# Where the context's keys and values are projected: in the opening rounds, or one batch in each round of the first stage

## What was changed

The projection of batch b's context moves to slot 1 of round b. It writes to the bank prep_ps, which the other preparations share, instead of the two score banks, and joins their chain of waits (prep_free). The two context loads stand later in the SP queue's order: behind the stack loads of batches 2 and 3. GpSimd adds the bias of the values batch by batch, five of them after the first stage's own loop.

```diff
-KV_AT = {-2: (8, 14), -1: (0, 2, 4, 10, 12, 14)}
+KV_SLOT = 1
...
-            load_ctx(0)
-
             def load_for_later(i):
 
-                if i == -2:
-                    load_ctx(1)
+                if i in (-1, 0):
+                    load_ctx(i + 1)
                 if i in (-2, -1):
                     fill_stack(i + 3)
                     load_x(i + 4)
...
                         rstd_step_(n)
+                        if n == B + 1:
+                            for b in range(3, B):
+                                v_ctx_bias(b)
...
-                    if lo == 0 and B // 2 > n - 3 >= 0:
-                        v_ctx_bias(2 * (n - 3))
-                        v_ctx_bias(2 * (n - 3) + 1)
+                    if lo == 0 and n >= 5:
+                        v_ctx_bias(n - 5)
...
             def kv_copy(b):
                 act.wait_ge(kv_psum, b + 1)
-                act.activation(k_ctx[:, S * b:S * b + S], s2_ps[b % 2][:, 0, :], ACT.Identity,
+                act.activation(k_ctx[:, S * b:S * b + S], prep_ps[:, 0, :], ACT.Identity,
                                bias=b_qk[:, 1, 1:2]).then_inc(kv_copied, 1)
-                act.activation(v_ctx[:, b].rearrange("p t d -> p (t d)"), s2_ps[b % 2][:, 1, :], ACT.Copy).then_inc(kv_copied, 1)
+                act.activation(v_ctx[:, b].rearrange("p t d -> p (t d)"), prep_ps[:, 1, :], ACT.Copy).then_inc(kv_copied, 1)
...
-                        if h in KV_AT.get(i, ()):
-                            kv_copy(kv_done)
-                            kv_done += 1
+                        if lo == 0 and h == KV_SLOT and has(i, lo):
+                            kv_copy(i)
...
-                if b >= 2:
-                    pe.wait_ge(kv_copied, 2 * (b - 1))
                 first = S * b
-                pe.matmul(s2_ps[b % 2][:, 0, :], w_att[:, 1, 1, :], ctxT[:, first:first + S], start=True, stop=True)
-                for k in range(NT):
-                    i = pe.matmul(s2_ps[b % 2][:, 1, k * D:(k + 1) * D], ctxT[:, first + k * P:first + (k + 1) * P], w_att[:, 1, 2, :],
+                pe.matmul(prep_ps[:, 0, :], w_att[:, 1, 1, :], ctxT[:, first:first + S], start=True, stop=True)
+                for k in range(NT):
+                    i = pe.matmul(prep_ps[:, 1, k * D:(k + 1) * D], ctxT[:, first + k * P:first + (k + 1) * P], w_att[:, 1, 2, :],
                                   start=True, stop=True)
                 i.then_inc(kv_psum, 1)
...
-                        if (i, h) == (0, 0):
-                            pe.wait_ge(kv_copied, 2 * B)
...
+                        if lo == 0 and h == KV_SLOT and has(i, lo):
+                            pe.wait_ge(*prep_free)
+                            kv_project(i)
+                            prep_free = (kv_copied, 2 * i + 2)
                         if h == 3 and has(i, lo):
                             if prep_free:
                                 pe.wait_ge(*prep_free)
...
-                        if h in KV_AT.get(i, ()):
-                            kv_project(kv_done)
-                            kv_done += 1
```

More of the change, by code:

```diff
@@ L633, in _ @@
                 ups = 0
-                kv_done = 0 if lo == 0 else B
                 for i in steps_of(lo):
```

## The program it belongs to

```python
x = x + L0_attn(layernorm(x))                 # 16 heads of 8: the "first stage"
# second attention, one head of 128:
Q = layernorm(x) @ Wq + bq
K = ctx_1024 @ Wk + bk                        # k_ctx in the kernel
V = ctx_1024 @ Wv + bv                        # v_ctx in the kernel
x = x + softmax(Q @ K.T / sqrt(128)) @ V
x = x + L0_ffn(layernorm(x))
x = x + L1_attn(layernorm(x))                 # one head, causal
x = x + L1_xattn(layernorm(x), ctx_1024)      # 16 heads of 8
x = x + L1_ffn(layernorm(x))
```

## Baseline

| | |
|---|---|
| time, median of 2 runs | 454.73 us (454.61 to 454.85) |
| the profiled execution's own time | 454.01 us |
| its span | 452.2 us |
| PE busy | 377.4 us, 83% of the span |
| DVE busy | 338.1 us, 75% |
| ACT busy | 266.4 us, 59% |
| POOL busy | 133.8 us, 30% |
| chain that ended last | PE 57%, DVE 22%, ACT 6%, issue 6% |
| context load, 2 of 512 KB | median 4.9 us from issue to landing |

### Profiler output for the unedited kernel

How to read it: one execution, slowest core, us unless ns; L and a number is a source line. 1 busy time by engine, 2 the same in 40 slices (tenths; PEclk the granted TensorE clock), 3 DMA queues, 4 the chain that set the end, 5 groups by cost and what they waited for, 6 DMA issues and landing times.

```text
span 452.2 us, 9411 instructions
## 1 busy us (share of the span) xinstructions
PE 377.4 (83%) x3224; PEld 225.3 (50%) x3224; DVE 338.1 (75%) x1002; ACT 266.4 (59%) x583; POOL 133.8 (30%) x209
## 2 busy tenths in 40 slices
PE   3527899999999968699978459999999999859792
PEld 2414445555554437469867314445445444426581
DVE  5344798889889435725785596889999996379997
ACT  2212687877777854666463215777777877755530
POOL 5422254335300001302232512336444222221120
PEclk9987899999999998999998956999999999969997
DMA  6231313221360000000000340211211200000003
GB/s 187 70 89 52 92 46 89 61 72 45 89 180 5 2 1 1 1 0 2 1 0 3 93 103 15 54 50 43 71 49 41 58 0 4 1 0 1 1 1 93
DMA packets 36261, 19.98 MB, mean 44 GB/s; under 512 B 4038, under 2 KB 35318, under 8 KB 36214
## 3 DMA queue, kind: packets, MB, share of 16 engines
q1 hardware_dynamic: 35894, 19.25, 15.9%
q10 hardware_dynamic: 320, 0.13, 0.1%
HBM read 5.58 MB, written 1.05 MB: 15 GB/s over the span
## 4 chain that ended last, share of the span: by engine, by line
PE 57%; DVE 22%; ACT 6%; issue 6%; POOL 3%; SPq 3%; DMA 2%; DVEq 0%; ACTq 0%; POOLq 0%
PE s_ps L1144 12%; PE pv_ps L1156 12%; PE s_ps L1124 6%; DVE late_sb L999 5%; DVE negmax_sb L767 4%; PE prep_ps L1082 3%; PE out_ps L1169 3%; SPq L392 3%; PE prep_ps L1086 2%; PE s_ps L1208 2%; ACT probT_sb L509 2%; PE s_ps L1257 2%; POOL rstd_sb L432 1%; ACT prob_sb L582 1%; PE prep_ps L1074 1%
## 5 line engine op out<-in xcount | busy, mean ns | idle before, releaser
L767 DVE TENSOR_REDUCE negmax_sb<-s_ps 128x2 bf16<-128x512 f32 x256 | 165.9, 690 | 35.0 <-PE s_ps L1124 32.3
L509 ACT ACTIVATE probT_sb<-s_ps 128x512 f32<-128x512 f32 x256 | 144.6, 597 | 42.1 <-PE s_ps L1144 40.4
L1144 PE MATMUL s_ps<-stack_sb 63*128 63x256 bf16 x512 | 91.7, 279 | 5.2 <-ACT probT_sb L509 4.3
L1124 PE MATMUL s_ps<-stack_sb 62*128 62x256 bf16 x512 | 70.9, 285 | 12.2 <-DVE negmax_sb L767 7.5
L1156 PE MATMUL pv_ps<-probT_sb,v_aug_sb 128*32 128x256 f32 x1024 | 70.2, 393 | 0.8 <-ACT probT_sb L509 0.8
L1144 PEld LDWEIGHTS s_ps<-stack_sb 63*128 63x128 bf16 x512 | 30.9, 95 | 59.3 <-ACT probT_sb L509 37.5
L430 POOL TENSOR_SCALAR rstd_sb<-mv_sb 128x2 f32<-128x2 f32 x32 | 7.1, 220 | 136.9 <-DVE mv_sb L724 136.8
L1124 PEld LDWEIGHTS s_ps<-stack_sb 62*128 62x128 bf16 x512 | 31.1, 96 | 24.1 <-DVE negmax_sb L767 15.5
L531 ACT ACTIVATE qkf_sb<-prep_ps,b_qk_sb 128x256 f32<-128x256 f32 x56 | 23.9, 470 | 30.7 <-PE prep_ps L1086 23.7
L1156 PEld LDWEIGHTS pv_ps<-probT_sb,v_aug_sb 128*32 128x32 f32 x1024 | 27.1, 110 | 26.3 <-issue 14.4
L329 POOL TENSOR_TENSOR rest_sb<-qkf_sb,parts_sb 128x512 f32<-128x512 f32 x14 | 16.2, 1157 | 71.0 <-DVE parts_sb L742 71.0
(11 more groups left out here) (169 smaller groups left out, 647.4 us busy)
## 6 DMA issues: line engine op xcount, KB each, us to landing
stack_sb<-parts_sb SPq DMA_DIRECT2D x192, 64.0 KB, 2.0
x_all_sb<-x SPq DMA_DIRECT2D x4, 256.0 KB, 3.3
ctxT_sb<-ctxT SPq DMA_DIRECT2D x2, 512.0 KB, 4.9
f_w_sb<-f_w SPq DMA_DIRECT2D x2, 512.0 KB, 3.7
out<-x_all_sb SPq DMA_DIRECT2D x4, 256.0 KB, 2.4
d_w_sb<-d_w SPq DMA_DIRECT2D x2, 320.0 KB, 3.7
w_att_sb<-w_att SPq DMA_DIRECT2D x2, 256.0 KB, 3.6
b_vo_sb<-b_vo SPq DMA_DIRECT2D x1, 512.0 KB, 5.0
```

The costliest lines, as they stand in the source:

```text
L509: act.activation(probT[:, c % 8], s2_ps[c % 2][:, :, :], ACT.Exp, scale=DH ** -0.5).then_inc(exp_ready, 1)
L767: dve.tensor_reduce(negmax[:, n % 2, :, max_column(h)], s1_ps[c % 3][:, :, :], axis=AX.X, op=ALU.max, negate=True).then_inc(max_ready, 1)
L1124: i = pe.matmul(s1_ps[(c + p) % 3][:, k, :], stack[rows, s3, 0, hp, k * P:(k + 1) * P], stack[rows, s3, 1, hp, :], start=True, stop=True)
L1144: i = pe.matmul(s2_ps[c % 2][:, k, :], stack[rows, s3, 1, h // 2, k * P:(k + 1) * P], stack[rows, s3, 0, h // 2, :], start=True, stop=True)
```

## Expected

The prediction took TensorE to bound the kernel where the change acts. It summed 454.7 + 0.8 + 7.6 + 2 + 1 = 466.1 us, took a little off for gaps, and gave 465.5 us, range 461 to 469.

## Measured

The edit cost 1.8% of the run time.

The changed kernel took 464.17 us (median of 11 runs, 461.87 to 466.06), the kernel before, measured beside it, 455.49 us (10 runs, 452.58 to 458.81). The ratio is 1.0183, 95% interval 1.0145 to 1.022: 8.7 us slower by the medians, 6.6 to 10.0 by the interval. The profiled execution took 467.0 us, with a span of 465.2 us. What the trace of the changed kernel has on top is followed up further down.

The account below looks back on a forecast made before the run.

Parts of the forecast that it names:

- The wait isn't removed, only moved: Round 0, head 1: TensorE waits some 10 us for the first context load, so head 2 starts half to one us later.
- the parts of batch 2 should be ready near 34: Opening: batch 2's parts ready near 34 us, then twelve issues to 42, so the first context load lands about 46.
- A projection costs 1.08 us on a saturated engine: Each round carries a projection of 1.08 us on TensorE, times 8 is 8.6 us, 7.6 of it not yet counted.
- The copies and the shared bank, 0.1 to 0.4 us a round: Each round at head 1: ScalarE's two copies queue behind another, the bank holds the next maximum transpose; 2 us in all.
- A low clock after the wait, 1 us: After round 0's context wait, TensorE's low clock falls on denser work, adding 1 us.
- The sum: Whole kernel: 454.7 + 0.8 (later head 2) + 7.6 (projections) + 2 (copies and bank) + 1 (low clock) = 466.1 us.
- Slower by over 2%, 0.76: Whole kernel: chance 0.76 of slower by over 2%, against 0.22 for within 2% and 0.02 for faster by over 2%.
- The strongest way to no slowdown: Context lands by 36 us, round 0 starts 11 us earlier, 8.6 to 10 us of added work leave about 453.5 us.

## Looking back

### Why the kernel became slower, and where the prediction held and missed

The change took a wait of 9.68 us out of the opening and put one of 10.98 us into round 0, and it moved eight projections from an opening with idle time on TensorE into rounds with almost none (0.01 us in a steady one). There each costs 1.17 us, of which 0.88 is more busy time of TensorE and 0.29 its wait until ScalarE has emptied the shared bank, and in the last two rounds 1.5 us. With the first context half issued one place earlier in the queue, and nothing else altered, the changed kernel took 451.69 us, 10.8 us less. With the projections left in the opening and the context loaded in time there too, the kernel took 441.37 us: their place in the rounds costs 10.3 us where no context wait is in the way, and 8.7 us (455.49 to 464.17) where both kernels have one. The measured slowdown is this cost of the projections' place. The gain that could have outweighed it, a round 0 that starts 11.5 us earlier, was lost to the wait for the context behind the stack load of batch 2.

Point by point:

- *The wait isn't removed, only moved.* Right. Round 0 began at 35.53 us, ran its first two slots of scores, and stopped until 47.55 us. The prediction had the context issued at 42 and landed at 46; it was issued at 43.06 and landed at 47.4. The step that was off is "the parts of batch 2 should be ready near 34": they were ready at 35.37. Without the projections between them TensorE's matmuls in the opening ran at half their rate (0.61 us for four score matmuls instead of 0.39), and that stretched the chain of row maxima and projections ahead of the parts. With the projections in the opening and the context in time, they were ready at 34.28. Slot 2 came 1.38 us later than before, not 0.8. That this is no further off is luck: slot 2 was put at 48 us and began at 49.53, and slot 2 of before, 0.8 us ahead of it in the sum and so near 47.2, began at 48.15.
- *A projection costs 1.08 us on a saturated engine.* The mechanism was right: with the matmuls doubled a steady round grew by the busy time that they added. The size was off. From the first projection matmul to the next other instruction it is 1.08 us in the rounds too (98.26 to 99.34), but the score matmuls of slots 2 and 3 behind it took 0.20 us less of TensorE than before, and what is left is 0.88 us a round. A second set of the six also cost 0.88. Why the score matmuls took less is not shown.
- *The copies and the shared bank, 0.1 to 0.4 us a round.* It measured 0.29 us in a steady round. It is a wait for the bank and no side cost: with the copies doubled the wait rose to 0.93 us. In rounds 6 and 7 the price was larger than foreseen: they grew by 1.5 us, half of it idle time of TensorE.
- *A low clock after the wait, 1 us.* Between slot 2 of round 0 and the first residual the distance to the kernel before grew from 1.38 to 3.15 us; 1.17 of that is round 1's, so at most 0.6 us is left for the clock there. Behind round 7, where the clock was lower than before, 0.54 us came on top. Together that is the 1 us of the forecast, though half of it in another place.
- *The sum.* 0.8 + 7.6 + 2 + 1 = 11.4 us was forecast, and the profiled executions show 11.4 by the last residual of the stage: 1.38 + 8.88 for rounds 1 to 7 + 1.14 for the clock. The match is in part luck: the rounds were put at 9.6 (7.6 + 2), 0.7 too much, and the other two terms together at 0.7 too little. The medians show a slowdown of 8.7, where 465.5 us meant one of 10.8. The time itself came closer, 464.17 us, because the kernel before measured 455.49 us and not 454.73 beside the changed one.
- *Slower by over 2%, 0.76.* It is 1.83%, with an interval of 1.45 to 2.2%. The chance was set too high for a forecast of 2.4% with several uncertain terms; the median lies in the class that was given 0.22, and the interval reaches into both.
- *The strongest way to no slowdown*, the context in place by 36 us, with 453.5 us. With the first context half issued one place earlier round 0 didn't wait for it, and the kernel took 451.69 us.

The Trainium skill's page "DMA: Bandwidth & Descriptors", section "Rules for kernel authors", says to issue a DMA early, compute, and wait on its semaphore late. The traces here agree and add a condition: early is a place in the issuing engine's program, where a load stands behind every semaphore wait and every issue ahead of it, here 7.64 us of issues and, ahead of those, the wait for parts that were ready at 35.37 us.

The traces differ by 13.0 us and the medians by 8.7. As far as the traces show, the surplus in that of the changed kernel is matmuls at a low rate, in three places. The first is behind the wait for the context. In the changed kernel's trace the matmuls ran at half rate from 47.55 to 56.92 us, 9.4 us. The first of these two rows is still at half rate, the second at full rate:

```profile
55.91 1.19 PE L1080 MATMUL prep_ps<-xnT_sb,w_att_sb 128*128 128x256 f32 x2
56.92 0.61 PE L1084 MATMUL prep_ps<-xnT_sb,w_att_sb 128*128 128x256 f32 x2
```

After the same wait the kernel with doubled matmuls was at full rate at 52.93 us, after 5.5 us, and the one with doubled copies at 51.98, after 4.0. The changed kernel with its first context half issued one place earlier, and so without the wait, took 28.94 us from slot 2 of round 0 to the first residual. The changed kernel itself took 31.18, so 2.2 us were lost here.

The second place is the 0.54 us behind round 7. The third is behind the first stage: eight matmuls of the feed-forward layer took 5.40 us in the changed kernel at a granted clock of 0.69 (203.1 to 208.6 us), and 3.89 us before at 1.00.

```profile
203.16 5.40 PE L1253 MATMUL s_ps<-f_xnT_sb,f_w_sb 128*128 128x512 f32 x8 [1.76 <-ACT f_xnT_sb L596]
```

```profile
191.62 3.89 PE L1257 MATMUL s_ps<-f_xnT_sb,f_w_sb 128*128 128x512 f32 x8 [1.76 <-ACT f_xnT_sb L596]
```

The same eight took 5.40 us with the first context half one place earlier too, but 3.89 us with the projection matmuls doubled or the copies doubled. In all of these the projections sit in the rounds, so moving them doesn't by itself bring the 1.5 us about. What decides it is not shown. The 1.5 us are nearly all that the two traces move apart behind the first stage (11.4 to 13.0 us). Together the three places make some 4 us, enough for the 2.8 us by which the profiled execution (467.0 us) lies above its median. That the shorter runs, down to 461.87 us, lacked such stretches is likely but not shown, since only one execution of each kernel left a trace.

### What to carry to other kernels

Before moving work out of a stage, see whether that stage has to last as long anyway. Eight projections were free in an opening that lasted until 35 us with or without them, and cost 1.17 us each, or more, in rounds where TensorE had 0.01 us of idle time. A wait for a load is cured by the load's place in its queue, not by moving its reader: the kernel before, with one load issued one place earlier, was 12.5 us faster, while the better of the versions with the work moved gained 2.2. When work joins a shared bank, count the time until the bank is emptied as well as the work, since an engine that is a quarter idle on average can still be late at that one point.

### What the runs showed of the hardware that was not expected

The granted clock that the profile gives and the rate of the matmuls disagree in some stretches. In this part of the changed kernel the clock reads 1.00:

```profile
50.00:60.00 10.00, 9.95 (x80) 4.20 (x76) 6.19 (x12) 6.42 (x16) 0.92 (x2) 1.00 0.01 2
```

Yet the sixteen matmuls of a weighted sum took 1.93 us at 53.07 and 1.07 us at 58.01, both within it:

```profile
53.07 1.93 PE L1152 MATMUL pv_ps<-probT_sb,v_aug_sb 128*32 128x256 f32 x16
```

```profile
58.01 1.07 PE L1152 MATMUL pv_ps<-probT_sb,v_aug_sb 128*32 128x256 f32 x16
```

The six matmuls of the first projection took 1.98 us (47.55 to 49.53), at a clock that also reads 1.00, and the same six 1.08 us later on (98.26 to 99.34). So here the durations, and not the clock column, tell the rate. The length of the stretch at half rate after an idle time of 11 us also varied: 9.4, 5.5 and 4.0 us in three traces that differ little up to there. The Trainium skill's page "TensorE: Matmul & The Clock Gate", section "What's actually happening", says of the slow matmuls at a kernel's start that their number is run-variable, and reports 6, 11 or 14 of them for one and the same kernel. The three traces here, of nearly the same kernel and behind an idle stretch within it, vary in the same way.
